# Another order of the turns and other PSUM banks in a four-layer graph network kernel

**Trace summary.** One profiled execution on the slowest core, in us unless ns is written; L12 is line 12 of the kernel. 1 busy time (PEld: TensorE's weight loads), 2 busy tenths in 40 slices (PEclk: granted clock), 3 DMA queues, 4 the chain that ended last, 5 costly groups with the idle time before them and its releaser, 6 DMA issues.

```text
span 112.0 us, 2534 instructions; the slowest of 8 cores (110.7 to 112.0 us)
## 1 busy us (share of the span) xinstructions
PE 105.8 (94%) x796; PEld 99.7 (89%) x796; DVE 88.7 (79%) x263; ACT 78.4 (70%) x214; POOL 49.4 (44%) x89
## 2 busy tenths in 40 slices
PE   7895999999999999999999999999979999999990
PEld 7784899999998999999999999999969889999990
DVE  0449879977889899997899998999998996885501
ACT  4542466588875798888696887989867897794240
POOL 6408968743224335832232464325688445122000
PEclk9999999999999999999999999999999999999999
DMA  3698300000000000000000000000000000101011
GB/s 91 76 263 302 124 6 0 0 0 0 3 9 0 3 0 0 0 6 0 0 0 0 6 3 0 0 0 6 3 0 0 0 6 3 47 0 47 0 53 47
DMA packets 2505, 3.09 MB, mean 28 GB/s; under 512 B 539, under 2 KB 1980, under 8 KB 2492
## 3 DMA queue, kind: packets, MB, share of 16 engines
q1 hardware_dynamic: 2348, 2.79, 8.7%
q10 hardware_dynamic: 144, 0.13, 0.3%
HBM read 2.40 MB, written 0.52 MB: 26 GB/s over the span
## 4 chain that ended last, share of the span: by engine, by line
PE 74%; issue 9%; POOL 7%; DVE 7%; ACT 1%; POOLq 0%
PE psum L810 14%; PE psum L828 8%; PE psum L833 8%; PE psum L829 8%; PE psum L817 7%; PE psum L1005 7%; PE psum L803 7%; PE psum L1092 6%; PE psum L823 4%; POOL rstd L364 3%; PE psum L1059 2%; DVE y L458 1%; PE psum L843 1%; PE psum L1035 1%; DVE ht_lo L409 1%
## 5 line engine op out<-in xcount | busy, mean ns | idle before, releaser
L383 POOL TENSOR_TENSOR state_lo<-state,state_hi 128x256 fp32r<-128x256 f32 x20 | 15.5, 775 | 27.7 <-ACT state_hi L693 27.7
L828 PE MATMUL psum<-m_hi,gate_hi 128*128 128x256 f32 x60 | 19.7, 329 | 0.0
L364 POOL TENSOR_TENSOR rstd<-var_eps,minus_half 128x2 f32<-128x2 f32 x16 | 12.3, 770 | 13.2 <-DVE var_eps L451 12.5
L833 PE MATMUL psum<-m_lo,gate_hi 128*128 128x256 f32 x60 | 17.1, 285 | 0.0
L829 PE MATMUL psum<-m_hi,gate_lo 128*128 128x256 f32 x60 | 16.8, 280 | 0.0
L706 ACT ACTIVATE r_gate<-psum,gate_b 128x256 f32<-128x256 f32 x20 | 9.5, 473 | 4.0 <-PE psum L833 3.7
L1005 PE MATMUL psum<-rh,gate_u 128*128 128x256 f32 x40 | 12.1, 383 | 0.0
L828 PEld LDWEIGHTS psum<-m_hi,gate_hi 128*128 128x128 f32 x60 | 11.3, 189 | 0.5
L829 PEld LDWEIGHTS psum<-m_hi,gate_lo 128*128 128x128 f32 x60 | 11.4, 189 | 0.3
L833 PEld LDWEIGHTS psum<-m_lo,gate_hi 128*128 128x128 f32 x60 | 11.3, 188 | 0.1
L810 PE MATMUL psum<-both_tr_hi,ht_hi 128*128 128x256 f32 x40 | 11.3, 306 | 0.0
(11 more groups left out here) (164 smaller groups left out, 313.8 us busy)
## 6 DMA issues: line engine op xcount, KB each, us to landing
gate_raw<-gates SPq DMA_DIRECT2D x1, 512.0 KB, 7.4
weight_raw<-weight SPq DMA_DIRECT2D x1, 448.0 KB, 6.9
x<-x SPq DMA_DIRECT2D x3, 128.0 KB, 6.6
...
```

Source lines behind the costliest of these rows:

```text
L364: pool.tensor_tensor(rstd[layer][g], var_eps[layer][g], minus_half[:], ALU.pow).then_inc(rstd_set[layer], 1)
L383: pool.tensor_tensor(state_lo[g], state[g], state_hi[g].bitcast(F32), ALU.subtract).then_inc(state_lo_set, 1)
L828: pe.matmul(out, gate_hi[:, which, :], v_hi, start=start, stop=False, skip_group_check=True)
L833: return pe.matmul(out, gate_hi[:, which, :], v_lo, start=False, stop=False, skip_group_check=True)
```

**Timings so far.**

| what | value |
|---|---|
| time, median of 3 | 113.78 us (113.6 to 113.99) |
| span of the profiled execution, slowest core | 112.0 us |
| spans of the 8 cores | 110.7 to 112.0 us |
| granted TensorE clock, mean by core | 0.997 to 1.000 of full speed |
| TensorE (PE) busy | 105.8 us, 94% |
| VectorE (DVE) busy | 88.7 us, 79% |
| ScalarE (ACT) busy | 78.4 us, 70% |
| GpSimd (POOL) busy | 49.4 us, 44% |
| chain that ended last, by engine | PE 74%, issue 9%, POOL 7%, DVE 7%, ACT 1% |

**Reference program.**

```python
h = jnp.maximum(_layernorm(x, axis=-1), 0.0)
x = x + _L0_gnn_ref(h, adj, adj, L0_gnn_Theta1, L0_gnn_bias)      # relu([h, Ah, A2h, ..] @ Theta + bias)
h = jnp.maximum(_layernorm(x, axis=-1), 0.0)
x = x + _L1_gnn_ref(h, adj, adj, ..., 5)                           # 5 gated steps
h = jnp.maximum(_layernorm(x, axis=-1), 0.0)
x = x + _L2_gnn_ref(h, L2_gnn_a, adj, adj)                         # attention, normed scores, softmax, sigmoid
h = jnp.maximum(_layernorm(x, axis=-1), 0.0)
x = x + _L3_gnn_ref(h, adj, adj, L3_gnn_weight_1)                  # [h, Ah, A2h, A3h] @ weights

def step(h, _):                                                    # the gated step of layer 1
    m_in = jnp.einsum('nm,bmd->bnd', in_matrix, h)
    m_out = jnp.einsum('nm,bmd->bnd', out_matrix, h)
    av = jnp.concatenate([m_in, m_out], axis=-1)
    u3 = h @ u3_w.T + u3_b
    z = jax.nn.sigmoid(av @ w3_w.T + w3_b + u3)
    r = jax.nn.sigmoid(av @ w4_w.T + w4_b + u3)
    hv = jnp.tanh(av @ w5_w.T + w5_b + (r * h @ u5_w.T + u5_b))
    h = (1.0 - z) * h + z * hv
```

**Patch.** No operation is added or removed, and no wait is written anew. The four lists are permuted, and nearly every turn of TensorE opens another bank. Since the wait of `take` is for the last reader of the same bank, other banks also mean that some turns wait for another reader than before. (Where the lists now say `hop0_a:0` or `result:0`, it is the same turn as `hop0_a` or `result:0.0`.) The diff, cut to the start and the end of the long lists, with GpSimd's list whole:

```diff
 VECTOR = """
-    stats0:0 adj_lo adj_t_lo:0.0 adj_t_lo:0.1 norm0:0 stats0:1 h0_lo:0 power0_lo:0.1 power0_lo:0.0 norm0:1 stats0:2
-    bias_lo h0_lo:1 stats0:3 norm0:2 x1:0 h0_lo:2 stats1:0 norm0:3 power1_lo norm1:0 x1:1 stats1:1 ht_lo:0.0 h0_lo:3
-    x1:2 gate_lo m_lo:0.0 stats1:2 norm1:1 rh:0.0 ht_lo:1.0 norm1:2 kept:0.0 lift:0.0 state:0.0 ht_lo:2.0 m_lo:1.0
...
+    stats0:0 adj_lo adj_t_lo:0.0 adj_t_lo:0.1 norm0:0 stats0:1 power0_lo:0.1 power0_lo:0.0 h0_lo:0 norm0:1 bias_lo
+    stats0:2 stats0:3 norm0:2 h0_lo:1 x1:0 stats1:0 h0_lo:2 norm0:3 norm1:0 ht_lo:0.0 x1:1 h0_lo:3 stats1:1 gate_lo x1:2
+    stats1:2 m_lo:0.0 norm1:1 power1_lo norm1:2 rh:0.0 ht_lo:1.0 kept:0.0 lift:0.0 state:0.0 m_lo:1.0 ht_lo:2.0
...
 SCALAR = """
-    adj_hi adj_t_hi:0.0 adj_t_hi:0.1 h0_hi:0 power0_hi:0.1 power0_hi:0.0 bias_hi h0_hi:1 h0_turned:0 hops0_b hops0_a
-    h0_turned:1 h0_hi:2 hops0:1 h0_turned:2 power1_hi hops0:2 h0_hi:3 h1_hi:0 state0:0 state_hi:0.0 gate_hi
...
+    adj_hi adj_t_hi:0.0 adj_t_hi:0.1 h0_hi:0 power0_hi:0.1 power0_hi:0.0 h0_turned:0 bias_hi hops0_a:0 hops0_b:0
+    h0_turned:1 h0_hi:1 h0_hi:2 h0_turned:2 hops0:1 hops0:2 h0_turned:3 h1_hi:0 h0_hi:3 state0:0 gate_hi state_hi:0.0
...
 TENSOR = """
-    wake@0 turn_adj:0.0@1 turn_adj:0.1@7 power0:0.1@3 power0:0.0@4 power0_rest:0.1 power0_rest:0.0 hop0_a@7
-    turn0:0@0 hop0_a_low hop0_b@6 turn0:1@5 hop0:1@1 out0:0@4 out0_hops:0 hop0_low:1 out0:1@6 turn0:2@0 power1@3
-    hop0:2@7 hop0_low:2 out0_hops:1 out0:2@2 turn1:0@4 out0_hops:2 turn0:3@7 adj:0.0@0 adj_low:0.0 hop0:3@6 u3:0.0@4
-    w4:0.0 w4_low:0.0 hop0_low:3 w5:0.0@5 turn1:1@2 w34:0.0 u5:0.0 adj:1.0@7 adj_low:1.0 out0:3@1 turn1:2@5
-    adj:2.0@3 u3:1.0@0 turn:0.1@2 w4:1.0 adj_low:2.0 w4_low:1.0 w5:1.0@6 adj:0.1@7 adj_low:0.1 w34:1.0 u5:1.0
...
-    adj_low:3.4 turn2:2@3 row:1@4 u3:3.4@6 w4:3.4 w4_low:3.4 column:2@0 w5:3.4@5 w34:3.4 u5:3.4 var:2@1 hop3:0@2
-    back_kept:3@4 turn3:0@6 back:3@7 row:2@0 hop3_low:0 hop3_c:0@4 attend_t0:1@7 attend_t1:1 out3:0.0@3 turn2:3@1
-    out3_hops:0 column:3@2 out3_c:0.0 row:3@5 var:3@0 attend_t0:2@7 attend_t1:2 turn3:1@4 hop3:1@0 hop3_low:1
-    hop3_c:1@1 out3:1.0@2 out3_hops:1 out3_c:1.0 turn3:2@1 attend_t0:3@0 attend_t1:3 hop3:2@3 hop3_low:2 hop3_c:2@0
-    out3:2.0@5 out3_hops:2 out3_c:2.0 hop3:3@4 turn3:3@6 hop3_low:3 hop3_c:3@0 out3:3.0@7 out3:3.1@2 out3_hops:3
+    wake@0 turn_adj:0.0@5 turn_adj:0.1@2 power0:0.0@0 power0:0.1@7 power0_rest:0.1 power0_rest:0.0 hop0_a:0@7 turn0:0@2
+    hop0_a_low:0 hop0_b:0@5 turn0:1@3 out0:0@0 out0_hops:0 hop0:1@6 out0:1@4 hop0_low:1 turn0:2@3 hop0:2@1 hop0_low:2
+    turn0:3@6 out0_hops:1 turn1:0@3 power1@1 adj:0.0@0 out0:2@5 out0_hops:2 adj_low:0.0 hop0:3@4 u3:0.0@7 w4:0.0
+    w4_low:0.0 w5:0.0@6 turn1:1@0 out0:3@3 hop0_low:3 w34:0.0 u5:0.0 adj:1.0@2 adj_low:1.0 turn1:2@0 u3:1.0@1 adj:2.0@5
+    turn:0.1@6 w4:1.0 w4_low:1.0 w5:1.0@4 adj_low:2.0 adj:0.1@7 adj_low:0.1 u3:0.1@0 w34:1.0 u5:1.0 w4:0.1 w4_low:0.1
...
+    turn:3.4@2 row:1@1 var:1@5 adj:3.4@6 adj_low:3.4 turn2:2@7 u3:3.4@5 w4:3.4 w4_low:3.4 w5:3.4@2 column:2@4 w34:3.4
+    u5:3.4 var:2@7 hop3:0@4 back_kept:3@2 turn3:0@6 back:3@0 hop3_low:0 row:2@6 hop3_c:0@1 attend_t0:1@7 attend_t1:1
+    out3:0@6 turn2:3@0 out3_hops:0 column:3@3 out3_c:0 row:3@7 var:3@0 attend_t0:2@5 attend_t1:2 turn3:1@3 hop3:1@1
+    hop3_low:1 hop3_c:1@5 out3:1@3 out3_hops:1 out3_c:1 turn3:2@2 attend_t0:3@4 attend_t1:3 hop3:2@7 hop3_low:2
+    hop3_c:2@4 out3:2@2 out3_hops:2 out3_c:2 turn3:3@5 hop3:3@4 hop3_low:3 out3:3.0@7 out3:3.1@1 hop3_c:3@6 out3_hops:3
 POOL = """
-    pick var_eps0:0 rstd0:0 var_eps0:1 rstd0:1 cheb0 var_eps0:2 rstd0:2 adj2_sum var_eps0:3 rstd0:3 var_eps1:0
-    rstd1:0 gate_sums var_eps1:1 state_lo:0.0 rstd1:1 var_eps1:2 rstd1:2 state_lo:1.0 state_lo:0.1 state_lo:2.0
-    state_lo:1.1 state_lo:0.2 var_eps1:3 rstd1:3 state_lo:2.1 state_lo:3.0 state_lo:0.3 weights3 state_lo:1.2
-    state_lo:2.2 state_lo:0.4 state_lo:3.1 state_lo:1.3 state_lo:2.3 rstd2:0 norm2:0 state_lo:3.2 state_lo:1.4 rs:0
-    state_lo:2.4 state_lo:3.3 x2_half:0 x2_half:1 rstd2:1 norm2:1 rstd2:2 norm2:2 state_lo:3.4 rs:1 rstd3:0 norm3:0
-    x2_half:2 rs:2 x2_half:3 rstd2:3 rstd3:1 norm3:1 rs:3 rstd3:2 rstd3:3
+    pick var_eps0:0 rstd0:0 var_eps0:1 rstd0:1 cheb0 var_eps0:2 rstd0:2 var_eps0:3 rstd0:3 adj2_sum var_eps1:0 rstd1:0
+    gate_sums var_eps1:1 state_lo:0.0 rstd1:1 var_eps1:2 rstd1:2 state_lo:1.0 state_lo:0.1 state_lo:2.0 state_lo:1.1
+    state_lo:0.2 var_eps1:3 rstd1:3 state_lo:2.1 state_lo:3.0 weights3 state_lo:0.3 state_lo:1.2 state_lo:2.2
+    state_lo:0.4 state_lo:3.1 state_lo:1.3 state_lo:2.3 rstd2:0 norm2:0 x2_half:0 state_lo:3.2 rs:0 state_lo:1.4
+    state_lo:2.4 state_lo:3.3 rstd2:1 norm2:1 x2_half:1 rstd2:2 norm2:2 state_lo:3.4 rs:1 rstd3:0 norm3:0 x2_half:2 rs:2
+    rstd2:3 rstd3:1 norm3:1 rs:3 rstd3:2 x2_half:3 rstd3:3
 """
```

More of the change, by code:

```diff
@@ L48 @@
 VECTOR = """
-    stats0:0 adj_lo adj_t_lo:0.0 adj_t_lo:0.1 norm0:0 stats0:1 h0_lo:0 power0_lo:0.1 power0_lo:0.0 norm0:1 stats0:2
-    bias_lo h0_lo:1 stats0:3 norm0:2 x1:0 h0_lo:2 stats1:0 norm0:3 power1_lo norm1:0 x1:1 stats1:1 ht_lo:0.0 h0_lo:3
-    x1:2 gate_lo m_lo:0.0 stats1:2 norm1:1 rh:0.0 ht_lo:1.0 norm1:2 kept:0.0 lift:0.0 state:0.0 ht_lo:2.0 m_lo:1.0
-    ht_lo:0.1 rh:1.0 m_lo:2.0 m_lo:0.1 kept:1.0 lift:1.0 rh:0.1 state:1.0 rh:2.0 kept:0.1 lift:0.1 state:0.1
-    ht_lo:1.1 x1:3 kept:2.0 stats1:3 ht_lo:0.2 lift:2.0 m_lo:1.1 state:2.0 m_lo:0.2 norm1:3 ht_lo:2.1 rh:0.2 rh:1.1
@@ new lines @@
+    stats0:2 stats0:3 norm0:2 h0_lo:1 x1:0 stats1:0 h0_lo:2 norm0:3 norm1:0 ht_lo:0.0 x1:1 h0_lo:3 stats1:1 gate_lo x1:2
+    stats1:2 m_lo:0.0 norm1:1 power1_lo norm1:2 rh:0.0 ht_lo:1.0 kept:0.0 lift:0.0 state:0.0 m_lo:1.0 ht_lo:2.0
+    ht_lo:0.1 rh:1.0 m_lo:2.0 m_lo:0.1 kept:1.0 lift:1.0 rh:0.1 state:1.0 rh:2.0 kept:0.1 lift:0.1 state:0.1 x1:3
+    ht_lo:1.1 stats1:3 ht_lo:0.2 lift:2.0 kept:2.0 state:2.0 m_lo:1.1 norm1:3 m_lo:0.2 ht_lo:2.1 rh:1.1 rh:0.2 ht_lo:3.0
+    m_lo:2.1 kept:1.1 lift:0.2 kept:0.2 lift:1.1 state:0.2 rh:2.1 m_lo:3.0 state:1.1 kept:2.1 ht_lo:0.3 lift:2.1
@@ new lines @@
+    state:2.1 m_lo:0.3 ht_lo:1.2 rh:3.0 ht_lo:2.2 rh:0.3 m_lo:1.2 kept:3.0 lift:3.0 kept:0.3 lift:0.3 state:3.0
+    state:0.3 m_lo:2.2 rh:1.2 ht_lo:0.4 ht_lo:3.1 rh:2.2 m_lo:0.4 kept:1.2 lift:1.2 rh:0.4 state:1.2 kept:2.2 lift:2.2
+    m_lo:3.1 state:2.2 ht_lo:1.3 kept:0.4 lift:0.4 state:0.4 ht_lo:2.3 rh:3.1 m_lo:1.3 x2:0 stats2:0 var_eps2:0 m_lo:2.3
+    rh:1.3 lift:3.1 kept:3.1 state:3.1 rh:2.3 ht_lo:3.2 lift:1.3 kept:1.3 kept:2.3 state:1.3 m_lo:3.2 spread:0 square:0
+    lift:2.3 ht_lo:1.4 variance:0 state:2.3 rh:3.2 m_lo:1.4 ht_lo:2.4 shift:0 kept:3.2 lift:3.2 state:3.2 rh:1.4
@@ new lines @@
+    scores_t1:0 m_lo:2.4 scores_t0:0 ht_lo:3.3 kept:1.4 peak:0 lift:1.4 nbias:0 state:1.4 rh:2.4 m_lo:3.3 x2:1 kept:2.4
+    stats2:1 var_eps2:1 inv_t1:0 lift:2.4 state:2.4 inv_t0:0 rh:3.3 values_t1:0 x2:2 values_t0:0 stats2:2 var_eps2:2
+    kept:3.3 lift:3.3 state:3.3 x3:0 spread:1 square:1 stats3:0 ht_lo:3.4 var_eps3:0 variance:1 power2_lo shift:1
+    m_lo:3.4 scores_t0:1 rh:3.4 spread:2 square:2 scores_t1:1 h3_lo:0 peak:1 variance:2 nbias:1 kept:3.4 lift:3.4
+    shift:2 inv_t0:1 x1_kept:3 values_t0:1 x2:3 stats2:3 inv_t1:1 var_eps2:3 values_t1:1 scores_t1:2 scores_t0:2
@@ L69 @@
+    norm2_dve:3 x3:1 peak:2 stats3:1 nbias:2 var_eps3:1 inv_t0:2 spread:3 square:3 values_t0:2 inv_t1:2 values_t1:2
+    variance:3 shift:3 h3_lo:1 x3:2 scores_t0:3 stats3:2 scores_t1:3 peak_t0:3 var_eps3:2 nbias_t0:3 peak_t1:3
+    nbias_t1:3 norm3_dve:2 inv_t0:3 values_t0:3 inv_t1:3 values_t1:3 result:0 h3_lo:2 x3:3 stats3:3 var_eps3:3 result:1
+    norm3_dve:3 h3_lo:3 result:2 result:3.1 result:3.0
 """
 SCALAR = """
-    adj_hi adj_t_hi:0.0 adj_t_hi:0.1 h0_hi:0 power0_hi:0.1 power0_hi:0.0 bias_hi h0_hi:1 h0_turned:0 hops0_b hops0_a
@@ L87 @@
-    raised_t0:2 raised_t1:2 h3_turned:0 hops3:0 hop_c:0 tanh:1 leaky_t0:2 h2:3 leaky_t1:2 minus_mean3:1 weights_t0:2
-    weights_t1:2 h3_hi:1 tanh:2 raised_t0:3 raised_t1:3 h3_turned:1 leaky_t0:3 hops3:1 leaky_t1:3 hop_c:1
-    weights_t0:3 weights_t1:3 h3_hi:2 h3_turned:2 tanh:3 hops3:2 hop_c:2 h3_hi:3 h3_turned:3 hops3:3 hop_c:3
+    adj_hi adj_t_hi:0.0 adj_t_hi:0.1 h0_hi:0 power0_hi:0.1 power0_hi:0.0 h0_turned:0 bias_hi hops0_a:0 hops0_b:0
+    h0_turned:1 h0_hi:1 h0_hi:2 h0_turned:2 hops0:1 hops0:2 h0_turned:3 h1_hi:0 h0_hi:3 state0:0 gate_hi state_hi:0.0
@@ new lines @@
+    power1_hi m_hi:0.0 r_gate:0.0 state0:1 state_hi:1.0 h1_hi:1 h1_hi:2 z_gate:0.0 cand:0.0 hops0:3 m_hi:1.0 state0:2
+    state_hi:0.1 state_hi:2.0 ht_hi:0.1 r_gate:1.0 m_hi:2.0 m_hi:0.1 z_gate:1.0 cand:1.0 r_gate:0.1 r_gate:2.0
+    z_gate:0.1 cand:0.1 ht_hi:1.1 z_gate:2.0 state_hi:1.1 state_hi:0.2 ht_hi:0.2 cand:2.0 m_hi:1.1 warm m_hi:0.2
+    state_hi:2.1 ht_hi:2.1 state0:3 r_gate:1.1 state_hi:3.0 r_gate:0.2 h1_hi:3 m_hi:2.1 z_gate:1.1 cand:1.1 z_gate:0.2
+    cand:0.2 r_gate:2.1 m_hi:3.0 z_gate:2.1 state_hi:0.3 ht_hi:0.3 cand:2.1 ht_hi:1.2 state_hi:1.2 m_hi:0.3 r_gate:3.0
```

(40 more changed lines are left out.)

**After the run.** Change in run time: -0.71%.

The changed kernel takes 112.81 us (median of 7 runs, 112.53 to 113.27), against 113.6 us for the kernel before in the same series (7 runs, 113.48 to 113.99). The ratio is 0.9929, with a 95% interval of 0.9904 to 0.9955: faster by 0.7%.

A forecast was written before the change was run, and what follows sets the result against it. The prediction took TensorE to bound the kernel, with some 1.8 us of its waiting open; about a third won back, 0.6 us, gave 113.78 - 0.6 = 113.2 us, with a range of 112.2 to 114.4 us.

The forecast's parts named there:

- TensorE bounds the kernel: Whole kernel: no order shortens TensorE's matmul work (0.117 us each), so the change wins or loses only where TensorE waits.
- the 1.8 us that lay open: TensorE's waiting: about 0.5 us from 30 to 50 us, about 1.3 us from 80 to 90 us; a third won back.
- the new bank delays hop0_a:0: Start: hop0_a:0 waits over a microsecond for VectorE to read bank 7, but this fits in TensorE's idle time until 11.15 us.
- GpSimd's x2_half:3 off the chain: Around 90 us: x2_half:3 (0.41 us) no longer precedes rstd2:3, so graph 3's normalisation comes up to 0.41 us sooner.
- The strongest way to the other side: Loop: new banks make TensorE wait for later readers, about 1.2 us net, giving 115.0 us; slower by over 0.3%: chance 0.26.

**Why the prediction was right in its direction and wrong in its place.**

The kernel became 0.8 us faster, 112.81 us against 113.6 us. The main cause: in the old order 12 of VectorE's 91 instructions with two inputs from SBUF (mostly kept, lifted and state, the update at the end of a gated step) took 0.6 to 1.15 us and not 0.42 us, since they started while GpSimd worked on a wide tile of its own. In 11 of the 12 cases that was a state_lo, which makes the low part of the state. That made VectorE late and was the larger part of the 1.6 us that TensorE waited in the gated loop; the new order leaves 0.3 us of waits there. The number that shows it: with GpSimd's state_lo turns cut to 2 of 256 columns, and nothing else changed, the old order took 112.24 us and the new one 112.38 us, against 113.6 and 112.81 us with full turns. TensorE's waits in the loop of the old order fell from 1.6 to 0.4 us. With most of the clashes gone, the new order is worth nothing that can be measured.

The Trainium skill, page "SBUF — State Buffer", section "SBUF: two separate sides", has VectorE and GpSimd share a port pair under an exclusive lock, which concerns VectorE instructions with two SBUF inputs against GpSimd ones that read SBUF. The trace agrees: kept took 0.96 us when it started 0.06 us behind a state_lo of 0.73 us, and in the new order ht_lo and x, which read PSUM and one tile of SBUF, took 0.41 and 0.42 us beside one. All 96 long VectorE instructions of the kernel before, on the 8 cores, ended 0.28 to 0.29 us behind the end of the GpSimd instruction that they ran into, however far into it they had begun. The rule speaks of any GpSimd instruction that reads SBUF; here the width mattered, as the same VectorE instructions took 0.41 to 0.43 us in all 137 cases beside a rstd or score_rs, which work on 1 or 2 columns. A clash lengthened GpSimd's side too: a state_lo took 0.72 to 0.75 us in the 176 cases of the two kernels in which no such VectorE instruction was running as it began, and up to 1.01 us where one had 0.41 us left.

Point by point:

- TensorE bounds the kernel, and an order can only win or lose where it waits. That held: there are 796 matmul records before and after, and its waits account for the gain: 1.3 us less in the loop, 0.2 us more at the end and some 0.35 us more at the start make 0.8 us.
- About a third of the 1.8 us that lay open is won, 0.6 us, 113.2 us with a range of 112.2 to 114.4 us. Measured were 112.81 us, 0.8 us (0.5 to 1.1 us by the ratio's interval) under before. Direction and size are near, but the third of 1.8 us was a guess, so that the size came out near was in part luck, and the sum put the open time in the wrong place: 0.5 us in the first half of the loop, none from 50 to 70 us, because that stretch served as the measure of density, and 1.3 us from 80 to 90 us. From 50 to 70 us the new order runs 163 matmuls and not 159; in the 40 us from 30 us on it runs 325 and not 314, which is 1.3 us at 0.117 us each. From 76.5 us to the end the waits rose from 1.8 to 2.0 us. With the new order in the loop alone, and banks that fit it, the kernel took 112.77 us, against 113.75 us for the kernel before in that series: the loop holds the whole gain. The busiest stretch of a kernel is not its limit.
- The mechanism was missing. The prediction counted waits and did not ask what made the producers late. The page before had the sign: kept, lifted and state at 496 to 534 ns, where m_lo, of the same size but with one input from PSUM, took 419 ns.
- At the start the new bank delays hop0_a:0 by over a microsecond, but that still fits in TensorE's idle time. It didn't fit. On two cores where VectorE began norm0:0 at nearly the same time (6.84 us before, 6.88 us after), hop0_b:0 began at 9.42 and 10.26 us and turn0:1 at 10.36 and 10.97 us. The wait for the bank itself was near the forecast: hop0_a:0 began 0.12 us behind the matmul ahead of it before, and 0.90 us behind it after. But it was not the only one: VectorE's h0_lo:0 now comes behind the power's low part, ran into GpSimd's preparation of weights and took 0.95 us in place of 0.42 us. Set against the matmuls done, some 0.35 us of that was left when layer 0 ran on. What the start alone costs in time is open: with the new order at the start alone and the old banks the kernel took 115.01 us, but with a bank wait of 0.7 us that the change itself does not have.
- GpSimd's x2_half:3 off the chain brings graph 3 up to 0.41 us sooner. It left, and graph 3 was not sooner: on the slowest cores rstd2:3 began at 89.97 us and not at 90.73 us, but TensorE was 0.8 us further by then, and its wait ahead of turn2:3 grew from 0.40 to 0.47 us. With the new order at the end alone, and the old banks, the kernel took 115.89 us, but with a wait of 1.7 us that arose at the cut, so it doesn't price the end.
- The strongest way to the other side: new banks tie TensorE to later readers. In the change this did not happen, since its banks fit its order. The danger was real and larger than said: the new order with the old banks took 118.47 us, 4.1% over the kernel before, where the prediction had priced it at 115.0 us.
